# Causal mask of an attention row maximum: added by matmuls into PSUM, or inside VectorE's reduction

### What does this kernel compute?

```python
x: (2, 1024, 256)
att = einsum('bhqd,bhkd->bhqk', q, k) * scale + alibi      # 16 heads, 4 key/value heads
att = att + triu(-inf, k=1)                                # causal mask
y   = einsum('bhqk,bhkd->bhqd', softmax(att), v)
x   = layernorm(x + y @ Wo)
x   = layernorm(x + shared_mlp(x) + top1_experts(x))
```

### Which lines change?

The mask matmul is gone from `max_tile`. A tile that crosses the diagonal is no longer reduced by one `tensor_reduce` over all its heads, but by one `tensor_tensor_reduce` for each head: it adds a mask row block, whose last 128 columns hold the triangle and whose columns before them are zero, writes the sum back to the same PSUM tile, and takes the maximum. The mask in SBUF grows from 128 to 512 columns. Tiles off the diagonal stay as they were. VectorE's loop over the units is written out.

```diff
-CB_ID, CB_MQK, CB_MKQ, CB_TRI, CB_ONE = 0, 128, 256, 768, 896
-CB_N = 1024
+CB_ID, CB_MQK, CB_MKQ, CB_TRI, CB_ONE = 0, 128, 640, 1152, 1280
+CB_N = 1408
...
-        mask_qk = cb[:, CB_MQK:CB_MQK + P]
+        mask_qk = cb[:, CB_MQK:CB_MQK + HG * P]
...
                 qi, h0, nh, k0, w, _ = A_TILES[t]
-                diag = qi * P - k0
                 for i in range(nh):
                     q = Q6[k][0:KROWS, h0 + i, qi * P:(qi + 1) * P]
                     o = ps[:, bank, i * w:(i + 1) * w]
-                    masked = diag < w
-                    mm = pe.matmul(o, q, K6[k][0:KROWS, k0:k0 + w], start=True, stop=not masked)
-                    if masked:
-                        mm = pe.matmul(o[:, diag:diag + P], id16, mask_qk, start=False, stop=True)
+                    mm = pe.matmul(o, q, K6[k][0:KROWS, k0:k0 + w], start=True, stop=True)
                 mm.then_inc(s_aps, 1)
...
             def reduce_tile(u, t):
                 qi, h0, nh, k0, w, second = A_TILES[t]
                 dve.wait_ge(s_aps, u * NA + t + 1)
+                if qi < 4 or second:
+                    for i in range(nh):
+                        h = h0 + i
+                        tile = ps[:, a_bank(u, t), i * w:(i + 1) * w]
+                        o = mx1[:, h:h + 1, qi - 4] if second else mx0[:, h:h + 1, qi]
+                        ins = dve.tensor_tensor_reduce(tile, tile, mask_qk[:, HG * P - w:HG * P], 1.0, -3e38,
+                                                       ALU.add, ALU.max, o)
+                    ins.then_inc(s_amax, 1)
+                    return
                 o = mx1[:, h0:h0 + nh, qi - 4] if second else mx0[:, h0:h0 + nh, qi]
...
             row_max(0)
-            with dve.Fori(0, LOOPS, 1) as it:
-                for k in range(STEP):
-                    row_max(it * STEP + (k + 1))
-            for u in range(LOOPS * STEP, NU - 1):
-                row_max(u + 1)
+            for u in range(1, NU):
+                row_max(u)
...
-    cb[:, CB_MQK:CB_MQK + P] = np.where(a[None, :] > a[:, None], big, 0)
+    cb[:, CB_MQK + 3 * P:CB_MQK + 4 * P] = np.where(a[None, :] > a[:, None], big, 0)
```

### What did one profiled run look like?

The page is one execution under the profiler, slowest core; times in us unless marked ns, Lnnn a source line. Parts: engine busy times, 40 slices in busy tenths (PEclk is TensorE's granted clock), DMA queues, the critical chain, the costliest instruction groups (busy, mean ns, idle before and its releaser), DMA issues.

```text
span 642.6 us, 8817 instructions
## 1 busy us (share of the span) xinstructions
PE 558.7 (87%) x2602; PEld 262.7 (41%) x2603; DVE 305.3 (48%) x630; ACT 214.2 (33%) x311; POOL 127.6 (20%) x186
## 2 busy tenths in 40 slices
PE   5957799999999999998597999999999888888870
PEld 2322333333333333332125665666655444544440
DVE  1459586868686868685007543222122322223221
ACT  1320255555565555565460021110122122211210
POOL 3511000000000000000001006830024443444433
PEclk9967699999999999999888699999999999999996
DMA  6498303112120313191962700220222111121111
GB/s 224 130 237 227 65 18 62 38 47 53 39 59 31 50 36 61 24 337 22 338 170 82 259 0 2 102 95 0 68 73 60 55 58 56 50 56 50 41 41 24
DMA packets 41327, 55.29 MB, mean 86 GB/s; under 512 B 5703, under 2 KB 29513, under 8 KB 41266
## 3 DMA queue, kind: packets, MB, share of 16 engines
q1 hardware_dynamic: 29490, 31.47, 18.5%
q10 hardware_dynamic: 8836, 15.36, 7.6%
q0 software_dynamic: 2976, 8.14, 4.1%
HBM read 36.26 MB, written 18.50 MB: 85 GB/s over the span
## 4 chain that ended last, share of the span: by engine, by line
PE 49%; DMA 14%; DVE 13%; issue 10%; POOL 6%; SPq 2%; ACT 2%; ACTq 1%; POOLq 1%; DVEq 0%
DMA out<-rows,tokj 9%; DVE mx L856 9%; PE ps L476 9%; PE ps L602 9%; PE ps L500 9%; PE ps L489 6%; PE ps L613 4%; PE ps L488 2%; PE ps L574 2%; DMA qk_or_dn<-mrow 2%; PE ps L444 2%; POOL zrs L1135 2%; POOL rows L1128 2%; DVE rows L1047 1%; SPq L296 1%
## 5 line engine op out<-in xcount | busy, mean ns | idle before, releaser
L856 DVE TENSOR_REDUCE mx<-ps 128x1 f32<-128x512 f32 (+4 forms) x312 | 186.4, 645 | 56.4 <-PE ps L478 42.2
L783 ACT ACTIVATE probs<-ps 128x1024 f32<-128x1024 f32 x144 | 140.4, 1021 | 115.8 <-PE ps L489 108.8
L476 PE MATMUL ps<-qk_or_dn 103*128 103x512 bf16 (+3 forms) x384 | 115.8, 344 | 17.4 <-DMA qk_or_dn<-qparts 7.1
L489 PE MATMUL ps<-qk_or_dn 103*128 103x512 bf16 x288 | 93.3, 391 | 6.9 <-ACT probs L783 6.7
L680 PE MATMUL ps<-wgu,tmp 128*128 x184 | 84.7, 603 | 4.9 <-issue 4.8
L476 PEld LDWEIGHTS ps<-qk_or_dn 103*128 103x128 bf16 x384 | 37.3, 99 | 124.8 <-DVE mx L856 99.8
L500 PE MATMUL ps<-probs,Vs 128*32 128x512 f32 x576 | 77.9, 613 | 1.3 <-ACT probs L783 1.2
L1047 DVE TENSOR_SCALAR rows<-rows,zmv,zrs 128x256 f32<-128x256 f32 x23 | 9.5, 414 | 101.2 <-POOL zrs L1135 101.2
L478 PE MATMUL ps<-cb 128*128 128x128 bf16 x256 | 52.7, 230 | 0.0
L680 PEld LDWEIGHTS ps<-wgu,tmp 128*128 128x128 f32 x184 | 33.1, 189 | 42.6 <-issue 42.5
L829 ACT ACTIVATE tmp<-ps 128x512 f32<-128x512 f32 x23 | 13.7, 597 | 93.6 <-PE ps L691 93.6
(11 more groups left out here) (110 smaller groups left out, 485.7 us busy)
## 6 DMA issues: line engine op xcount, KB each, us to landing
wgu<-in_gu ACTq DMA_DIRECT2D x8, 1024.0 KB, 6.2
qk_or_dn<-qparts SPq DMA_DIRECT2D x48, 128.0 KB
yT<-yU SPq DMA_DIRECT2D x16, 256.0 KB, 2.1
qk_or_dn<-in_dn SPq DMA_DIRECT2D x8, 512.0 KB, 8.2
qparts<-tmp SPq DMA_DIRECT2D x8, 384.0 KB, 3.1
tmp<-xs SPq DMA_DIRECT2D x23, 128.5 KB, 2.1
tmp<-yT SPq DMA_DIRECT2D x34, 64.0 KB
xs<-rows ACTq DMA_DIRECT2D x1, 2056.0 KB
```

The costliest lines, as they stand in the source:

```text
L476: mm = pe.matmul(o, q, K6[k][0:KROWS, k0:k0 + w], start=True, stop=not masked)
L489: mm = pe.matmul(o, K6[k][0:KROWS, kb * P:(kb + 1) * P], Q6[k][0:KROWS, :, qi * P:(qi + 1) * P], start=kb != qi, stop=True)
L783: act.activation(probs[:, 4 * (s % 3) + 2 * hb:4 * (s % 3) + 2 * hb + 2, :], ps[:, 4 + 2 * hb:6 + 2 * hb, :], ACT.Exp, scale=SCALE).then_i ...
L856: dve.tensor_reduce(o, ps[:, a_bank(u, t), 0:nh * w].rearrange("p (h w) -> p h w", h=nh), AX.X, ALU.max).then_inc(s_amax, 1)
```

### What were the times without the change?

| what | value |
|---|---|
| median of 3 executions | 646.47 us (646.07 to 650.15) |
| span of the profiled execution | 642.6 us |
| PE busy in the span | 558.7 us (87%) |
| DVE busy in the span | 305.3 us (48%) |
| ACT busy in the span | 214.2 us (33%) |
| PE / DVE / ACT busy in the 40 us from 120 to 160 us | 38.19 / 30.47 / 23.19 us |
| granted clock in that stretch | 1.00 |
| the row-max reductions (L856) | 312 from 38.7 to 298.8 us, 186.4 us busy |
| the mask matmuls of the max tiles (L478) | 256, 52.7 us busy |

### Did it help?

New time over old: 1.0067, so slower.

| | before | after |
|---|---|---|
| median of 16 executions each | 648.21 us (646.07 to 651.95) | 653.04 us (649.07 to 657.99) |
| ratio, 95% interval | | 1.0067 (1.004 to 1.0094) |
| span of the profiled execution | 642.6 us | 647.2 us |
| PE / DVE busy in the span | 558.7 / 305.3 us | 547.0 / 318.7 us |
| PE / DVE busy from 103 to 307 us | 192.98 / 147.59 us | 183.97 / 157.69 us |

The kernel is 0.67% slower, about 4.3 us.

A forecast was written before the change was run, and what follows sets the result against it. TensorE and VectorE were taken to bound the attention loop in turn. About 2.1 us a unit, 15 us for seven units, plus about 3 for unit 0 took 646.5 us to 664 us, range 648 to 690.

The forecast's parts named there:

- That VectorE bounds the wide tiles and the masks matter little: Attention loop: VectorE paces runs of wide row-max tiles; reductions hold 18.4% of the chain, mask matmuls only 3.4%.
- The worth of the masks: Row-max tiles: removing mask matmuls gains 1.1 us a unit, 1.3 with what leaves each bank's handover.
- VectorE's added work: Row-max tiles crossing the diagonal: splitting plus the new instructions' extra cost gives VectorE 4.7 us more a unit.
- The first, 1.5 us: Multi-head row-max tiles: one instruction a head repeats the fixed 165 ns of a reduction, 1.5 us a unit.
- The second, 3.2 us: The 32 new instructions a unit: PSUM write-back and accumulator cost a guessed 100 ns each, 3.2 us a unit.
- How much of it vanishes in VectorE's slack: Early narrow tiles and the change of unit: VectorE's idle time absorbs 1 to 1.5 of 4.7 us; 3.4 reach the chain.
- Unit 0, 3 us: Unit 0's row-max tiles are almost purely VectorE's, in runs of 5.80 and 4.76 us, and add about 3 us.
- The other side, 638 us: Row-max tiles: new instruction no dearer than the reduction, 1.5 us hidden, masks' 1.3 us returned; faster by over 1%: 0.11.

The follow-up runs named there:

- a second comparison: The changed kernel, unaltered, run once more beside the kernel before on one chip: 653.46 us, ratio 1.0058 (1.0028 to 1.0088).
- the kernel with both masks: Mask matmuls put back into the changed kernel beside VectorE's new instructions, mask value halved: 656.87 us, ratio 1.0147 to the kernel before.

### Why was the prediction right in direction and wrong in size?

**Main cause.** VectorE sets the pace of the wide row-max tiles, and the change takes work from TensorE and gives more to VectorE. It is measured by the steady time of one attention unit, from one unit's copy of its finished row maxima to the next unit's: 33.10 us before. With VectorE's loop written out and nothing else it is 33.01 us. With VectorE's new instructions as well, the mask matmuls kept, it is 34.22 us (+1.21). Taking the mask matmuls out then gives back 0.82, to 33.40 us. The net 0.30 us a unit makes 2.2 us over the seven steps from unit 0's copy to unit 7's. A further 0.6 us in one trace and 1.6 us in the other falls into the first of these steps, where the granted clock was low for longer. Together it is 2.85 and 3.85 us, beside measured losses of 0.67% and, in a second comparison, 0.58% (4.3 and 3.8 us).

**That VectorE bounds the wide tiles and the masks matter little: right.** The forecast read this from the chain of waits, where mask matmuls held 3.4% and reductions 18.4%. In the kernel after, reductions hold 39.3%; with only the loop written out they hold 23.6%. TensorE's weight loads for row-max tiles, from 103 to 307 us, waited for VectorE 73.7 us before and 90.9 us after (47.8 + 43.1). The list of waits before:

```profile
PEld ps L476 <- DVE mx L856: 73.7, 138, 0.8
```

and after:

```profile
PEld ps L474 <- DVE mx L856: 47.8, 90, 0.8
PEld ps L474 <- DVE mx L861: 43.1, 72, 0.8
```

**The worth of the masks, 1.3 us a unit: too high.** Without them the unit fell by 0.76 us, with the new reductions by 0.82. The chain's 3.4% of 33 us is 1.1 us, but part of what leaves it is only replaced by a wait for VectorE: with the mask matmuls left out and plain reductions kept, reductions hold 24.7% of the chain in place of 18.4%. A mask matmul shows as 0.06 us in the chain of the kernel before though its record has 226 ns:

```profile
150.02 0.06 PE ps L478
```

The Trainium skill ("VectorE: DVE Perf Modes", section on the TRN2 errata) prices a matmul of FD columns at max(60, 6+FD) cycles of 2.4 GHz, by its formula an estimated 56 ns for 128. This trace agrees, with its 0.06 us.

**VectorE's added work, 4.7 us a unit: the step that failed.** Measured it is 1.9 us: VectorE's busy time in a unit is 24.55 us with only the loop written out and 26.48 us with the new instructions beside the mask matmuls. The forecast had two terms.

The first, 1.5 us for splitting multi-head tiles into one instruction a head, added up record durations (an estimated 0.30 us for 128 columns, 0.69 recorded for 512). Records of consecutive instructions overlap: four plain maxima of 128 columns take 0.79 us from start to next start, not 1.2. With the masks left out, the split made VectorE's busy time 0.5 us longer (24.27 to 24.79) and the unit 0.33 us.

The second, 3.2 us, was a guess of 100 ns an instruction for the write to PSUM and the accumulator. The accumulator read is indeed a second instruction of 141 ns, which is more than the guess, but the next add starts while it runs. Start to start the new instruction is 0.25 us at 128 columns against 0.20 plain, and 0.65 at 512 against about 0.61. From the kernel with the split into plain maxima to the kernel after, VectorE's busy time grew by 1.5 us a unit (24.79 to 26.25), 46 ns an instruction, and the unit by 0.73 us. The Trainium skill (same page, section "Two Vector instructions with no wait between them") says that an operation which also writes out its accumulator is two instructions; the trace agrees: beside the adds it has 230 accumulator reads from 60 to 320 us.

**How much of it vanishes in VectorE's slack, 1 to 1.5 us of the 4.7: about right as a share.** Of the 1.9 us, 1.2 reached the unit, so 0.7 vanished. With the sizes measured, the forecast's own sum gives 1.2 - 0.8 = 0.4 us a unit, and 0.3 with the 0.1 that the written-out loop saves, in place of 2.1; for seven units 2.1 us in place of 15.

**Unit 0, 3 us: too high for VectorE's own work, and open for the time.** VectorE reduces unit 0's tiles in four runs. Together they took 22.24 us before, and 23.99 us in both traces of the kernel after: 1.75 us more. The sums of four windows cut at the runs, before and after:

```profile
sum 22.24, PE 17.56 PEld 6.55 DVE 22.20 ACT 2.01 POOL 1.84; mean PE 4.39 PEld 1.64 DVE 5.55 ACT 0.50 POOL 0.46
```

```profile
sum 23.99, PE 17.39 PEld 5.23 DVE 23.99 ACT 2.14 POOL 2.69; mean PE 4.35 PEld 1.31 DVE 6.00 ACT 0.53 POOL 0.67
```

The end of unit 0, the copy of its row maxima, came at 67.06 and 69.60 us after, at 67.88 before, and at 66.79 in the kernel with only the loop written out. That scatter hides any effect of 1 to 2 us.

**The other side, 638 us, if the new instruction costs no more than the plain one: half right.** The new instruction costs nearly what the plain one costs, but the masks gave 0.8 us and not 1.3, and the extra work did not hide in VectorE's slack.

**The granted clock, which the forecast didn't have.** When unit 0's row maxima are finished the granted clock is at its lower level (1.2 GHz): before, from 66 to 71 us it is 0.50, and TensorE is busy for 1.99 of the 5 us. It comes back to full some 7 to 13 us after that copy (twice 14 us times what the mean clock of each line below lacks of 1). The lines below are the 14 us from the copy on (busy us and count of PE, PEld, DVE, ACT and POOL, then the granted clock, DMA share and GB/s). Three kernels have the mask matmuls. Before, with only the loop written out, and with VectorE's new instructions beside the mask matmuls:

```profile
67.88:81.88 14.00, 11.93 (x57) 5.08 (x57) 7.81 (x14) 4.76 (x5) 0.00 (x0) 0.67 0.42 76
```

```profile
66.79:80.79 14.00, 11.95 (x57) 5.08 (x57) 7.77 (x14) 4.78 (x5) 0.00 (x0) 0.67 0.45 76
```

```profile
68.43:82.43 14.00, 11.64 (x62) 5.09 (x66) 9.11 (x35) 5.37 (x6) 0.00 (x0) 0.74 0.43 76
```

Without mask matmuls, first with plain reductions (unsplit, then one for each head), then the kernel after in its first and its second trace, and that kernel with VectorE's loop kept:

```profile
65.93:79.93 14.00, 11.14 (x40) 3.91 (x41) 7.19 (x14) 4.51 (x5) 0.00 (x0) 0.60 0.40 75
```

```profile
67.26:81.26 14.00, 11.16 (x41) 3.94 (x41) 7.83 (x18) 4.88 (x5) 0.00 (x0) 0.63 0.46 76
```

```profile
67.06:81.06 14.00, 10.99 (x39) 3.80 (x40) 8.20 (x34) 4.45 (x5) 0.00 (x0) 0.60 0.43 75
```

```profile
69.60:83.60 14.00, 11.20 (x36) 3.41 (x36) 7.20 (x30) 4.06 (x4) 0.00 (x0) 0.52 0.40 75
```

```profile
69.19:83.19 14.00, 10.84 (x40) 3.76 (x41) 8.27 (x34) 4.38 (x5) 0.00 (x0) 0.63 0.40 76
```

The mean clock is 0.67 to 0.74 with the mask matmuls and 0.52 to 0.63 without them, with plain reductions as with the new ones. In the same order, the step from unit 0 to unit 1 took 2.30, 2.29 and 1.33 us more than a steady unit, and 3.05, 2.65, 2.91, 3.90 and 2.25 us without the masks. So the longer low clock goes with the absence of the mask matmuls and not with VectorE's new instruction, and roughly the step is longer the lower the clock. Two traces of one kernel differ by 1 us in it, and the two kernels with plain reductions also have a bias of zero. That removing the matmuls is the cause, and by what way, is therefore suggested and not shown.

**What stays open.** The steps between the copies hold 2.85 and 3.85 us of a loss of about 4 us; unit 0's 1.75 us of VectorE's work lie ahead of them and may add to it. The rest of the profiled spans is no measure: the shared MLP has a stall of 2.3 to 2.6 us of TensorE in every trace but the one of the kernel before, also where the loop and the plain reductions were kept. It adds 2.6 us to the difference of the two profiled spans, and by the seven traces that have it it isn't an effect of the change. With one trace of the kernel before, that isn't certain.

### What carries over to other kernels?

Price a chain of VectorE instructions by start-to-start distances in a timeline, not by record durations: here a 128-column reduction of 0.28 us by its record costs 0.20 us in a row of its like. When work moves from an engine that shares the pace to one that sets it, even a cheap instruction (46 ns more on VectorE, 32 times a unit) can eat what the other engine got back. Where whole times scatter by 1% and a loop repeats, the distance of one event in the trace resolves 0.1 us a round.

### What did the runs show of the hardware?

- The add-and-maximum instruction with an accumulator leaves two records (719 and 141 ns at 512 columns). The next one starts 0.65 us after it, as the accumulator read starts.
- Looped or written-out code made 0.09 us a unit in the kernel with plain reductions. With the new instruction, the loop kept together with a semaphore increment ahead of each masked tile made 1.06 us a unit (34.46 against 33.40), as "issue" in the chain.
- The DMA of 8 KB of row maxima came late once in the kernel with only the loop written out and once in the kernel with both masks (3.06 and 3.20 us of the chain against 1.83 and 1.85) and made one unit 1.2 us longer each time (34.23 against 33.01, 35.38 against 34.22).
- Without the mask matmuls TensorE's granted clock over the 14 us from unit 0's last copy was 0.52 to 0.63 in five traces, with them 0.67 to 0.74 in three.
